# The conditions' products of a two-layer recurrence in two scaled 16-bit halves

### What does this kernel compute?

```python
# x (64,128,512); cond = cond_1024 (64,512); all weights 512x512
f, i = sigmoid(x @ W_f.T + b_f), sigmoid(x @ W_i.T + b_i)
s = f + i + 1e-8
new = (i / s) * (x @ W_h.T + b_h)
L = cumsum(log(f / s + 1e-8), axis=1)
Lp = concatenate([0, L], axis=1)
hidden = cumsum(exp(L[:, -1:] - Lp[:, :-1]) * new, axis=1) + exp(L) * cond[:, None]
x1 = x + hidden
# second layer, a recurrence over the 128 steps, h0 = 0
vz, vr, vh = cond @ C_z + b_z, cond @ C_r + b_r, cond @ C + b     # the conditions
for t in range(128):
    z = sigmoid(x1[:, t] @ W_z + h @ U_z + vz)
    r = sigmoid(x1[:, t] @ W_r + h @ U_r + vr)
    hh = tanh(x1[:, t] @ W + (r * h) @ U + vh)
    h = (1 - z) * h + z * hh
    out[:, t] = x1[:, t] + h
```

### What was edited?

The condition vector and the three condition matrices are each brought to scaled fp16 halves, and each condition is 48 fp16 products (three products of halves) in place of 16 fp32 ones. The matrices are loaded into two fp32 places in turn (CF), and all share one place for the halves (CW). VectorE finds the largest magnitudes at the end of pairs 7, 9 and 13; GpSimd combines them at pairs 8, 10 and 14 (that of the vector at pair 4); VectorE makes the scales in pairs 7, 9, 11 and 15; ScalarE makes the high halves at the end of pairs 9, 13 and 17, and VectorE the low ones at the end of pairs 11, 15 and 19. In the odd pairs (h = 1) VectorE begins with the low half of the next chunk of x. TensorE's condition groups stand at the start of pairs 13, 17 and 21. The bias addition also scales back. Some semaphores are merged.

```diff
--- before.py
+++ after.py
@@ -80,7 +80,11 @@
 
         W2 = over("W2", w_at, 12288, F16).rearrange("p (i h k n) -> p i h k n", i=3, h=2, k=KT)
         U = over("U", w_at + 24576, 12288, F16).rearrange("p (g h k n) -> p g h k n", g=3, h=2, k=KT)
-        CW = over("CW", w_at + 24576, 6144).rearrange("p (g k n) -> p g k n", g=3, k=KT)
+
+
+        CF = [over("CF0", w_at + 32768, 2048), over("CF1", w_at + 24576, 2048), over("CF2", w_at + 32768, 2048)]
+        CW = over("CW", w_at + 40960, 4096, F16).rearrange("p (h k n) -> p h k n", h=2, k=KT)
+        CS = AR[:, 11776:12032].bitcast(F16).rearrange("p (h k b) -> p h k b", h=2, k=KT)
         XB = [a.rearrange("p (h k n) -> p h k n", h=2, k=KT) for a in (stage[1].bitcast(F16), over("XB1", xs_at + 16384, 4096, F16))]
         XP = [a.rearrange("p (g e n) -> p g e n", g=3, e=KT) for a in (over("XP0", wh_at, 6144), AR[:, 0:6144])]
         YL = AR[:, 6144:8192].rearrange("p (t e b) -> p t e b", t=TC, e=KT)
@@ -103,8 +107,8 @@
         B2 = sb("B2", 12)[:, :].rearrange("p (g e) -> p g e", g=3)
         V = sb("V", 12 * B)[:, :].rearrange("p (g e b) -> p g e b", g=3, e=KT)
 
-        mx, ag, ee, er, up, dn = (sb(n, 11 + NCH) for n in ("mx", "ag", "ee", "er", "up", "dn"))
-        dx1, ux1, bound = sb("dx1", 3), sb("ux1", 3), sb("bound", 4)
+        mx, ag, ee, er, up, dn = (sb(n, 15 + NCH) for n in ("mx", "ag", "ee", "er", "up", "dn"))
+        dx1, ux1, bound, dc = sb("dx1", 3), sb("ux1", 3), sb("bound", 4), sb("dc", 3)
         dx = sb("dx", 3 * NCH)[:, :].rearrange("p (c g) -> p c g", g=3)
         bx = sb("bx", KT * NCH)[:, :].rearrange("p (c e) -> p c e", e=KT)
         ST = sb("ST", 10 * KT * B)
@@ -126,6 +130,8 @@
 
         X1, W1S, REST, XS0 = 6, 7, 10, 11
 
+        CS0 = XS0 + NCH
+
         def stage_at(n):
             return x1c[1] if n == W1H else stage[STAGE[n]]
 
@@ -166,7 +172,9 @@
             return begins.index((g, e)) + 1 if (g, e) in begins else None
         C_ORDER = (1, 2, 0)
         C_STAGE = {1: CR, 2: CH, 0: CZ}
-        C_PAIR = {2 * WIDE + 2: 1, 2 * WIDE + 3: 2, 2 * WIDE + 4: 0}
+        C_PAIR = {13: 1, 17: 2, 21: 0}
+
+        C_LARGEST, C_SCALE, C_HIGH, C_LOW = {7: 0, 9: 1, 13: 2}, {9: 0, 11: 1, 15: 2}, {9: 0, 13: 1, 17: 2}, {11: 0, 15: 1, 19: 2}
         W2_ORDER = (1, 0, 2)
         B_ORDER = (0, 2, 1)
 
@@ -183,7 +191,8 @@
             r, s = split_turn(q)
             c = (q + 3) // 2
             return ([W1S + 2, W1S] if q == 1 else [W1S + 1] if q == 2 else []) + ([r] if s == 1 else []) \
-                + ([XS0 + c] if q % 2 and WIDE <= c < NCH else []) + ([X1] if q == NQ - 4 else [])
+                + ([XS0 + c] if q % 2 and WIDE <= c < NCH else []) + ([X1] if q == NQ - 4 else []) \
+                + ([CS0] if q == 7 else []) + ([CS0 + 1 + C_SCALE[q]] if q in C_SCALE else [])
 
         SCALED = [i for q in range(NQ) for i in scaled_turn(q)]
 
@@ -198,15 +207,17 @@
         d_w1 = [sem(f"d_w1_{i}") for i in range(len(W1_PIECES))]
         d_x0 = [sem(f"d_x0_{k}") for k in range(KT)]
         d_x = [sem(f"d_x_{i}") for i in range(3)]
-        d_b1, d_cond, d_b2 = sem("d_b1"), sem("d_cond"), sem("d_b2")
-        d_stage = {n: sem(f"d_stage_{n}") for n in range(3, 12)}
+        d_b, d_cond = sem("d_b"), sem("d_cond")
+        d_stage = {n: sem(f"d_stage_{n}") for n in range(3, 12) if n not in (CR, CZ, CH)}
+        d_cw, s_chi, s_clo = [sem("d_cw_0"), sem("d_cw_1")], sem("c_hi"), sem("c_lo")
+        s_maxc, s_allc, s_dc = sem("max_c"), sem("all_c"), sem("dc")
         d_x1d = [sem("d_x1d_0"), sem("d_x1d_1")]
         s_lateraw = sem("s_lateraw")
         d_early = [sem("d_early_0"), sem("d_early_1")]
         d_add, d_sum = [sem("d_add_0"), sem("d_add_1")], [sem("d_sum_0"), sem("d_sum_1")]
         d_x1r = [sem(f"d_x1r_{i}") for i in range(4)]
         d_out = [sem(f"d_out_{i}") for i in range(4)]
-        d_last = {tt: sem(f"d_last_{tt}") for tt in LAST}
+        d_last = sem("d_last")
         s_ones, s_mask, s_lzero = sem("ones"), sem("mask"), sem("lzero")
         s_hzero = sem("hl_zero")
         s_w1hi, s_w1lo, s_x0hi, s_x0lo = sem("w1hi"), sem("w1lo"), sem("x0hi"), sem("x0lo")
...
@@ -504,8 +515,12 @@
                 if q == 2 * WIDE:
 
                     sp.wait_ge(s_mm[2], 4 * WIDE)
-                    for g in C_ORDER:
-                        sp.dma_start(CW[:, g], by_k(staged[C_STAGE[g]])).then_inc(d_stage[C_STAGE[g]], 16)
+                    for n in range(2):
+                        sp.dma_start(CF[n], staged[C_STAGE[C_ORDER[n]]]).then_inc(d_cw[n % 2], 16)
+                if q == 12:
+
+                    sp.wait_ge(s_clo, 3)
+                    sp.dma_start(CF[2], staged[C_STAGE[C_ORDER[2]]]).then_inc(d_cw[0], 16)
                 r = split_turn(q - 4)[0]
                 if r is not None and r < 4 and split_turn(q)[1] == 0:
                     sp.wait_ge(s_slo, 2 * (r + 1))
...
@@ -607,13 +621,22 @@
                 act.wait_ge(d_stage[SPLIT[r]], 16)
                 if r >= 3:
 
-                    act.wait_ge(s_cmm, 3)
+                    act.wait_ge(*((s_clo, 5), (s_clo, 7), (s_cmm, 3))[r - 3])
                 act.activation(split_place(r)[:, 0], stage_k(SPLIT[r]), ACT.Abs, accum_out=mx[:, scale(r)]).then_inc(s_maxw, 1)
 
             def split_hi(r, half):
                 k = slice(2 * half, 2 * half + 2)
                 act.wait_ge(s_up, scaled(r))
                 act.activation(split_place(r)[:, 0, k], stage_k(SPLIT[r])[:, k], ACT.Copy, scale=up[:, scale(r)]).then_inc(s_shi, 1)
+
+            def c_high(n):
+                act.wait_ge(s_up, scaled(CS0 + 1 + n))
+                if n:
+
+                    act.wait_ge(s_cmm, n)
+                for half in range(2):
+                    k = slice(2 * half, 2 * half + 2)
+                    act.activation(CW[:, 0, k], by_k(CF[n])[:, k], ACT.Copy, scale=up[:, scale(CS0 + 1 + n)]).then_inc(s_chi, 1)
 
             def early_hi():
                 act.wait_ge(d_early[0], 2 * 16 * KT)
...
@@ -784,6 +807,8 @@
                     magnitudes(r)
                 if s in (1, 2):
                     split_hi(r, s - 1)
+                if q in C_HIGH:
+                    c_high(C_HIGH[q])
                 if q == NQ - 2:
                     early_hi()
             exps(NQ - 1)
@@ -897,12 +922,13 @@
 
             def rest_largest():
 
-                dve.wait_ge(d_b1, 16)
+                dve.wait_ge(d_b, 32)
                 dve.wait_ge(d_cond, 16)
                 dve.tensor_reduce(bound[:, 0:1], B1[:, 2], AX.X, ALU.max, apply_absolute_value=True).then_inc(s_rest, 1)
                 dve.tensor_reduce(bound[:, 1:2], CT.rearrange("p k b -> p (k b)"), AX.X, ALU.max,
                                   apply_absolute_value=True).then_inc(s_rest, 1)
                 dve.wait_ge(s_rest, 2)
+                dve.tensor_copy(mx[:, scale(CS0)], bound[:, 1:2]).then_inc(s_maxc, 1)
                 dve.tensor_tensor(mx[:, scale(REST)], bound[:, 0:1], bound[:, 1:2], ALU.add).then_inc(s_rest, 1)
 
             w1h_largest()
...
@@ -995,6 +1021,8 @@
                     dve.wait_ge(s_allh, 1)
                 elif i == X1:
                     dve.wait_ge(s_bound, 5)
+                elif i >= CS0:
+                    dve.wait_ge(s_allc, i - CS0 + 1)
                 elif i >= XS0:
                     dve.wait_ge(s_allx, i - XS0 + 1)
                 else:
@@ -1010,12 +1038,15 @@
                 dve.tensor_scalar(dn[:, c], ee[:, c], least, f, ALU.max, ALU.mult).then_inc(s_dn, 1)
                 dve.wait_ge(s_inv, n)
                 dve.tensor_scalar(up[:, c], er[:, c], 2.0 / least, 2.0 ** 13 / room, ALU.min, ALU.mult).then_inc(s_up, 1)
-                if i >= XS0:
+                if XS0 <= i < CS0:
 
                     dve.wait_ge(s_dn, n)
                     dve.tensor_scalar(dx[:, i - XS0], dn[:, W1S:W1S + 3], dn[:, c], None, ALU.mult).then_inc(s_dx, 1)
                     dve.wait_ge(s_up, n)
                     dve.tensor_scalar(bx[:, i - XS0], B1[:, 2], up[:, scale(W1S + 2)], up[:, c], ALU.mult, ALU.mult).then_inc(s_bx, 1)
+                if i > CS0:
+                    dve.wait_ge(s_dn, n)
+                    dve.tensor_scalar(dc[:, i - CS0 - 1:i - CS0], dn[:, c], dn[:, scale(CS0)], None, ALU.mult).then_inc(s_dc, 1)
                 if i == X1:
                     dve.wait_ge(s_dn, n)
                     dve.tensor_scalar(dx1[:, :], dn[:, 0:3], dn[:, c], None, ALU.mult).then_inc(s_dx1, 1)
@@ -1090,12 +1121,32 @@
                 dve.scalar_tensor_tensor(out=SW[i][:, 1, k], in0=by_k(sw_from[i])[:, k], scalar=up[:, scale(i)],
                                          in1=SW[i][:, 0, k], op0=ALU.mult, op1=ALU.subtract).then_inc(s_swlo[i], 1)
 
+            def conditions():
+
+                dve.wait_ge(s_up, scaled(CS0))
+                dve.tensor_scalar(CS[:, 0], CT, up[:, scale(CS0)], None, ALU.mult).then_inc(s_chi, 1)
+                dve.wait_ge(s_chi, 1)
```

(58 more changed lines are left out.)

### What does the profiler show before the change?

The page is one execution under the profiler, slowest core; times in us unless marked ns, Lnnn a source line. Parts: engine busy times, 40 slices in busy tenths (PEclk is TensorE's granted clock), DMA queues, the critical chain, the costliest instruction groups (busy, mean ns, idle before and its releaser), DMA issues.

```text
span 1518.3 us, 57908 instructions
## 1 busy us (share of the span) xinstructions
PE 1508.2 (99%) x24650; PEld 1184.1 (78%) x24650; DVE 1317.7 (87%) x2897; ACT 1062.1 (70%) x2475; POOL 304.0 (20%) x329
## 2 busy tenths in 40 slices
PE   9999999999999999999999999999999999999998
PEld 6875544444444467779999999999999999999998
DVE  7999889999999889888888888888888888887787
ACT  7989799999999834556666666666666666656333
POOL 1100111111111014322222222222222222222222
PEclk9999999999999999999999999999999999999999
DMA  5156356465638978633333333333333333320000
GB/s 198 33 160 215 87 143 168 115 163 139 194 84 126 121 135 97 82 52 24 48 21 48 48 20 48 35 33 48 21 48 48 21 48 21 48 41 3 32 32 31
DMA packets 544978, 116.85 MB, mean 77 GB/s; under 512 B 520144, under 2 KB 527056, under 8 KB 536016
## 3 DMA queue, kind: packets, MB, share of 16 engines
q1 hardware_dynamic: 537712, 82.73, 31.4%
q0 software_dynamic: 7008, 30.41, 10.8%
HBM read 66.47 MB, written 33.55 MB: 66 GB/s over the span
## 4 chain that ended last, share of the span: by engine, by line
PE 97%; DVE 1%; issue 1%; ACT 0%; DMA 0%; SPq 0%; DVEq 0%
PE ps L1399 33%; PE ps L1501 22%; PE ps L1464 22%; PE ps L1513 12%; PE ps L1485 5%; PE ps L1417 2%; PE ps L1366 1%; DVE ST L1244 0%; DMA raw<-in_x 0%; PE ps L1430 0%; DVE Lb L1086 0%; ACT ST L849 0%; DVE AR L1211 0%; DVE RL L1279 0%; DVE ST L1307 0%
## 5 line engine op out<-in xcount | busy, mean ns | idle before, releaser
L1399 PE MATMUL ps<-XH,WH 128*128 128x512 f16 x1872 | 404.7, 379 | 0.0
L1399 PEld LDWEIGHTS ps<-XH,WH 128*128 128x128 f16 x1872 | 183.1, 98 | 220.2 <-issue 0.3
L1501 PE MATMUL ps<-HL,U 128*128 128x64 f16 x8016 | 275.3, 193 | 1.8 <-DVE HL L1323 1.7
L1501 PEld LDWEIGHTS ps<-HL,U 128*128 128x128 f16 x8016 | 259.1, 98 | 8.2 <-issue 3.2
L1612 POOL TENSOR_TENSOR ST<-ST 128x256 f32<-128x256 f32 x127 | 107.6, 847 | 461.3 <-ACT ST L842 461.3
L820 ACT ACTIVATE ST<-ST 128x128 f32<-128x128 f32 x254 | 72.0, 310 | 170.4 <-DVE ST L1244 170.3
L1513 PE MATMUL ps<-HL,U 128*128 128x64 f16 x4064 | 163.1, 194 | 0.0
L1244 DVE SCALAR_TENSOR_TENSOR ST<-ps,dn,AR 128x128 f32<-128x128 f32 (+1 forms) x320 | 108.9, 373 | 45.7 <-PE ps L1513 43.5
L1244 DVE SCALAR_TENSOR_TENSOR ST<-ps,dn,XP 128x128 f32<-128x128 f32 x315 | 107.6, 373 | 40.0 <-PE ps L1513 37.5
L1513 PEld LDWEIGHTS ps<-HL,U 128*128 128x128 f16 x4064 | 138.6, 98 | 0.1
L1501 PEld LDWEIGHTS ps<-RL,U 128*128 128x128 f16 x3952 | 131.8, 98 | 5.8 <-issue 0.7
(11 more groups left out here) (194 smaller groups left out, 2965.0 us busy)
## 6 DMA issues: line engine op xcount, KB each, us to landing
x_scratch<-AR SPq DMA_DIRECT2D x16, 1024.0 KB, 5.3
AR<-in_x POOLq DMA_DIRECT2D x15, 1024.0 KB, 8.0
AR<-HB POOLq DMA_DIRECT2D x11, 1024.0 KB, 6.9
raw<-x_scratch SPq DMA_DIRECT2D x88, 128.0 KB, 4.4
out_y<-raw SPq DMA_DIRECT2D x11, 1024.0 KB, 4.3
raw<-in_x SPq DMA_DIRECT2D x10, 1024.0 KB, 7.3
ST<-in_x SPq DMA_DIRECT2D x5, 1024.0 KB, 7.3
out_y<-AR SPq DMA_DIRECT2D x4, 1024.0 KB, 4.2
```

Source lines behind the costliest of these rows:

```text
L1399: op = pe.matmul(ps[b][:, :], v[:, g, wp, k, e * P:(e + 1) * P], y[:, xp, k, :], start=n == 0, stop=n == 11)
L1501: pe.matmul(ps[b][:, col:col + B], U[:, g, uh, k, e * P:(e + 1) * P], S[:, k, 0], start=opens, stop=False, skip_group_check=True)
```

### How long did it take before?

| | before |
|---|---|
| median of three runs | 1521.76 us |
| the profiled execution's own time | 1520.18 us |
| span of the profile | 1518.3 us |
| TensorE busy | 1508.2 us (99%) |
| VectorE busy | 1317.7 us (87%) |
| ScalarE busy | 1062.1 us (70%) |
| GpSimd busy | 304.0 us (20%) |

### Did it help?

New time over old: 0.9968, so close to no change.

The kernel after takes 1516.41 us (median, 1514.69 to 1517.43) against 1521.03 us for the kernel before in the same comparison (1520.31 to 1522.38). The ratio is 0.9968, with a 95% interval from 0.9958 to 0.9978: a gain of 4.9 us, between 3.3 and 6.4 us. The prediction was 1517.8 us, from 1521.8 us.

A forecast was written before the change was run, and what follows sets the result against it. The prediction took TensorE to bound the kernel where the change acts: 6.4 us gained on products, less about 2.4 us of waits, is a gain of 4.0 us, to 1517.8 us, 8 times in 10 between 1515.2 and 1521.8.

The forecast's parts named there:

- The price of the new groups: TensorE's conditions: three groups of 48 fp16 products of 64 columns take 4.20 us, as the kernel's existing 144 such products do.
- how much VectorE's delay costs, and where: VectorE falls some microseconds behind at pairs 15 to 19; TensorE waits 2 to 3 us, before pairs 14, 16 and 18.
- some 18 us of new work: VectorE, pairs 7 to 19: three reductions of 2.27 us, six low halves of 1.27, about 22 small instructions of 0.15.
- the term for the products: TensorE's conditions: 10.56 us of fp32 groups removed, 4.20 us of fp16 products put in; TensorE alone gains 6.4 us.
- some 15 us of room: VectorE, 138 to 340 us: 21.1 us idle, less the 6.4 us removed from TensorE, leaves about 15 us.
- The strongest way to the other side: VectorE's parts precede low halves and gates; ScalarE waits; TensorE waits over 10 us in all: 1525.5 us; slower given 0.06.

### Why was the prediction nearly right, and where it missed?

**The main cause of the gain: TensorE's own time for the conditions.** TensorE sets the time of the first layer and was never idle around the change (busy for all of the 202 us from 138 to 340 us). Its three fp32 condition groups took 3.52 us each, 10.56 us; the same conditions in 48 fp16 products each take 1.40 us, 4.2 us. That is 6.4 us less for TensorE, of which 5.5 us are left after its waits. With only the products put back to fp32, and all new work of the other engines kept, the kernel took 1522.3 us and the kernel before, in the same comparison, 1521.5 us; the gain of 4.9 us (1516.4 us against 1521.0) was gone. With the fp32 groups only moved to pairs 13, 15 and 17 it took 1520.9 us, the same as before.

**The price of the new groups was right.** The prediction took 4.20 us from 144 products of the same shape elsewhere in the kernel; from the start of each group to the start of the next product it was 1.40, 1.39 and 1.39 us, the same to 0.02 us.

The Trainium skill, "TensorE: Matmul & The Clock Gate", section "Wait — 56ns, not 53.3ns?", puts back-to-back products at the full clock at their columns over 2.4 GHz and about 2.5 ns: an estimate of 29.2 ns for 64 columns. The trace agrees: 4.20 us for 144 products and 1.40 us for the 48 of a condition group are 29.2 ns each, and 62.16 us for 288 products of 512 columns are 215.8 ns, where the page has 215.7.

**The step that missed: how much VectorE's delay costs, and where.** The prediction let VectorE fall behind and TensorE wait 2 to 3 us for the low halves of x ahead of pairs 14, 16 and 18. There is no wait at any of them: the low halves of x were ready some 2 us before pairs 14 and 18 wanted them. TensorE waits instead for the low halves of the condition matrices, made at the end of pairs 11 and 15: 0.70 us at pair 13, where it was ready at 216.39 us and they were done at 216.98, and 0.15 us at pair 17, 0.85 us in all. The prediction did not set those deadlines against VectorE's delay at all. It also charged VectorE some 18 us of new work. Measured was 15.5 us over the whole kernel: instructions of one engine overlap in the profile, so a reduction listed with 2.27 us moves the next by 2.20, two low halves take 2.47 us and not 2.54, and the small instructions of 0.15 us start 0.07 to 0.12 us apart. On TensorE this makes 6.4 - 0.85 = 5.5 us where the prediction had 6.4 - 2.4 = 4.0. The measured gain of 4.9 us (3.3 to 6.4) can't tell the two apart; it is the trace that shows the miss. That the time came within 1.4 us of the forecast rests on the term for the products, and half of that distance is the kernel before, 1521.0 us in this comparison and 1521.8 in the prediction. The waits, their cause and their place were not foreseen.

**VectorE's room was nearly used up, but not overdrawn.** The prediction had some 15 us of room for 18 us of work, so that VectorE would fall behind; the work was 15.5 us and just fitted. Over the 13 pairs and three groups from the end of pair 7 on, VectorE's idle time fell from 22.6 to 4.8 us. With one more reduction ahead of each of the six parts, 13.6 us of work in all, the kernel took 1529.0 us, 12.0 us more than the change.

**The strongest way to the other side was real, but not in this order of the work.** It said that VectorE's parts ahead of the gates would hold up ScalarE, and the two delays would add. In the change they stand at the end of the pair, behind everything that ScalarE waits for. With the same parts ahead of the gates the kernel took 1523.7 us, 7.1 us more than the change: ScalarE's logarithms waited 14.5 us for the gates instead of 6.2, VectorE 10.1 us for ScalarE instead of 2.4, and TensorE 5.9 us for the low halves of x. The same work in another place of the same pairs turns a gain of 4.9 us into a loss of 2.3 us.

What stays open: the interval of the measured gain is 3 us wide, so the 0.6 us between the 5.5 us on TensorE and the 4.9 us measured can't be told from scatter. The recurrence took 1.15 us longer in the profile of the change than in that of the kernel before, and 0.5 to 1.0 us longer in three variants of the change; whether the change does that is not shown.

### What carries over to other kernels?

Price small fp32 products by the chain's pieces: where TensorE is the limit, three fp16 products of halves in place of one fp32 took 40% of its time here (4.2 of 10.56 us), and splitting cost the time of engines with room and 0.85 us of waits. Put the splitting behind all that another engine waits for in the same round: here, with both helpers nearly full, the engine that was held up passed the delay back, and equal work ahead of the gates cost 7 us more. For each new part write down the one deadline that the bounding engine has for it, the new one too, not only the old ones. To price a short piece, take it from start to start: here the chain put 0.16 and 0.15 us of waiting into the first two groups.

### What did the runs show of the hardware that was not expected?

After some waits of TensorE its granted clock fell, and that costs beside the wait. In the kernel with the parts ahead of the gates, after a wait of 2.73 us at 271 us, the next 64 products took 15.51 us, against 13.99 us for 64 after a wait of 2.71 us at 204 us. Its busy times and granted clock (PEclk):

```profile
200.00:230.00 30.00, 27.30 (x169) 12.92 (x167) 28.56 (x46) 27.78 (x48) 4.34 (x4) 1.00 0.60 157
...
260.00:290.00 30.00, 27.27 (x136) 12.16 (x135) 27.41 (x50) 27.76 (x51) 4.35 (x4) 0.94 0.52 137
```

So of two waits of the same length one lowered the mean granted clock of its stretch to 0.94 and cost 1.5 us more, and the other did not. From 273.7 to 277.0 us the granted clock was 0.52, so it stood at the lower of its two levels, 1.2 GHz, for nearly all of that. With more work on VectorE a wait of 3.31 us came ahead of a condition group, and the 288 products behind that group took 64.01 us instead of 62.32. In that kernel a wait of 1.97 us ahead of 358.53 us lowered the clock too, the group behind it took 1.98 us in the chain instead of 1.56, and two waits of 2.51 us did not:

```profile
340.00:380.00 40.00, 38.03 (x211) 17.89 (x210) 39.52 (x63) 36.46 (x66) 6.38 (x5) 0.96 0.51 120
```

The length of the wait alone does not decide it in these rows. The Trainium skill, "TensorE: Matmul & The Clock Gate", section "What's actually happening", describes a gate that passes a part of a 2.4 GHz clock by how busy the array has lately been; these rows agree as far as the clock, from 50 us to the end of the pairs, falls only behind idle time.
